# Audio tower on one core: router logits kept with turned sign, one operation for the test of the maximum, two semaphores dropped, second tile's input loaded earlier

## The edit

The logits are kept with turned sign: the centred router weights, which are folded into the output projection, are made with opposite sign, the term from the other projection is multiplied by -1, and the bias is subtracted. The minimum of the turned logits is then the negated maximum, and the exponential is taken with scale -1. The test for the maximum and the product with the row of preferences become one operation. `deviation_ready` and `r_slot` are dropped, and with each the wait for it; `shift_ready["f"]` and `r_row` come after them on the same engine. The second tile's input is issued right behind `c_rw`, ahead of the feed-forward weights, instead of behind all constants.

```diff
+            load_x(1)
             sp.dma_start(c_win_f[:, :, :], w_in).then_inc(w_f, 16)
...
             def t_load_x(m):
-                if not first(m):
+                if not isinstance(m, int) or m > 1:
                     load_x(m)
...
-                        pool.tensor_tensor(out=deviation[:, :], in0=var[k][:, :], in1=rstd[k][:, :],
-                                           op=ALU.mult).then_inc(deviation_ready, 1)
+                        pool.tensor_tensor(out=deviation[:, :], in0=var[k][:, :], in1=rstd[k][:, :], op=ALU.mult)
...
             def r_scatter(m):
-                pool.wait_ge(r_slot, m + 1)
...
-                nc.scalar.activation(r_exp[:, :], lg[:, :], ACT.Exp, bias=neg_max[:, :],
+                nc.scalar.activation(r_exp[:, :], lg[:, :], ACT.Exp, bias=neg_max[:, :], scale=-1.0,
...
-                v.scalar_tensor_tensor(rw_centred[:, :, :], pb1[:, 0:NE].unsqueeze(1).broadcast_to([P, KT, NE]), -1.0 / D,
-                                       c_rw[:, :, :], ALU.mult, ALU.add).then_inc(wtern, 1)
+                v.scalar_tensor_tensor(rw_centred[:, :, :], pb1[:, 0:NE].unsqueeze(1).broadcast_to([P, KT, NE]), 1.0 / D,
+                                       c_rw[:, :, :], ALU.mult, ALU.subtract).then_inc(wtern, 1)
...
-                dve.wait_ge(deviation_ready, m + 1)
-                c.mark(v.tensor_scalar(res_b[:, D:D + NE], pb0[:, QKV1:QKV1 + NE], deviation[:, :], None, ALU.mult))
+                c.mark(v.tensor_scalar(res_b[:, D:D + NE], pb0[:, QKV1:QKV1 + NE], deviation[:, :], -1.0, ALU.mult, ALU.mult))
...
-                c.link(v.scalar_tensor_tensor(lg[:, :], res_m[:, D:D + NE], rstd["b"][:, :], c_rb[:, :], ALU.mult, ALU.add))
-                v.tensor_reduce(neg_max[:, :], lg[:, :], axis=AX.X, op=ALU.max, negate=True).then_inc(r_max, 1)
+                c.link(v.scalar_tensor_tensor(lg[:, :], res_m[:, D:D + NE], rstd["b"][:, :], c_rb[:, :], ALU.mult, ALU.subtract))
+                v.tensor_reduce(neg_max[:, :], lg[:, :], axis=AX.X, op=ALU.min).then_inc(r_max, 1)
...
-                c.link(v.tensor_scalar(best[:, :], lg[:, :], neg_max[:, :], 0.0, ALU.add, ALU.is_ge))
-                c.link(v.tensor_tensor(best[:, :], best[:, :], c_prefer[:, :], ALU.mult))
+                c.link(v.scalar_tensor_tensor(best[:, :], lg[:, :], neg_max[:, :], c_prefer[:, :], ALU.is_equal, ALU.mult))
...
-                v.tensor_copy(slot_now[:, :], slot_f[:, :]).then_inc(r_slot, 1)
+                v.tensor_copy(slot_now[:, :], slot_f[:, :])
```

More of the change, by code:

```diff
@@ L296, in audio_tower @@
             "heads_done", "heads_ready", "heads_transposed", "oT_ready", "y_done", "y_read", "out_ready"))
-        deviation_ready = sem("deviation_ready")
-        (r_max, r_sum, r_onehot, r_ranked, r_read, r_slot, r_scattered) = (sem(f"r_{k}") for k in (
+        (r_max, r_sum, r_onehot, r_ranked, r_read, r_scattered) = (sem(f"r_{k}") for k in (
             "max_ready", "exp_sum_ready", "chosen", "ranks_done", "ranks_read",
-            "slots_ready", "scattered"))
+            "scattered"))
         chains = {k: sem(f"chain_{k}") for k in ("dve_t", "dve_a", "dve_f", "dve_b", "dve_r", "dve_e")}
```

## The computation

```python
def _L1_ffn_ref(hidden_states, router_w, router_b, w1, w2, w3):
    ...
    route = jax.nn.softmax(hidden_states @ router_w + router_b, axis=2)
    max_prob = jnp.max(route, axis=2).reshape(-1, 1)
    max_ind = jnp.argmax(route, axis=2).reshape(-1)
    ...
    for e in range(N_EXPERTS):
        mask = (max_ind == e)[:, None]
        xe = jnp.where(mask, x, 0.0)
        oe = jax.nn.silu(xe @ w1[e]) * (xe @ w2[e]) @ w3[e]
        out = out + jnp.where(mask, oe, 0.0)
    out = out.astype(jnp.bfloat16) * max_prob
```

## Baseline

| | |
|---|---|
| median of 3 executions | 1138.35 us (1131.82 to 1138.77) |
| profiled execution, its own time | 1134.3 us |
| its span | 1132.4 us |
| TensorE matmul, busy | 984.7 us, 87% |
| VectorE, busy | 830.1 us, 73% |
| ScalarE, busy | 716.9 us, 63% |
| GpSimd, busy | 395.9 us, 35% |
| chain that ended last: issue, VectorE, TensorE, GpSimd, DMA | 31%, 26%, 17%, 12%, 6% |
| the same chain, instruction queues of VectorE and GpSimd (DVEq, POOLq) | 1%, 1% |

### Its profile

One profiled execution on the slowest core, in us unless ns is written; L12 is line 12 of the kernel. 1 busy time (PEld: TensorE's weight loads), 2 busy tenths in 40 slices (PEclk: granted clock), 3 DMA queues, 4 the chain that ended last, 5 costly groups with the idle time before them and its releaser, 6 DMA issues.

```text
span 1132.4 us, 31018 instructions
## 1 busy us (share of the span) xinstructions
PE 984.7 (87%) x9414; PEld 775.7 (69%) x9447; DVE 830.1 (73%) x2772; ACT 716.9 (63%) x1901; POOL 395.9 (35%) x1219
## 2 busy tenths in 40 slices
PE   2778898898999999889988898999988788999995
PEld 2656666666666666666666666666666577888885
DVE  2537888888888888888888888888887654555553
ACT  2336777777777777777777777777777532233321
POOL 2012444433444344433344433444344311222222
PEclk9978999999999999999999999999999999999998
DMA  7371111111111111111111111111111541222221
GB/s 235 109 182 35 35 42 43 41 41 45 42 41 48 41 41 58 41 49 41 41 41 41 41 41 46 42 41 48 41 35 44 139 175 34 55 58 60 59 56 40
DMA packets 83622, 67.43 MB, mean 60 GB/s; under 512 B 47549, under 2 KB 73184, under 8 KB 83456
## 3 DMA queue, kind: packets, MB, share of 16 engines
q1 hardware_dynamic: 74160, 51.27, 15.8%
q0 software_dynamic: 3680, 9.38, 2.3%
q10 hardware_dynamic: 5744, 6.29, 2.1%
HBM read 36.69 MB, written 30.53 MB: 59 GB/s over the span
## 4 chain that ended last, share of the span: by engine, by line
issue 31%; DVE 26%; PE 17%; POOL 12%; DMA 6%; ACT 3%; SPq 2%; POOLq 1%; DVEq 1%; ACTq 0%
PE bank_a L622 6%; PE bank_b L622 4%; PE bank_a L625 3%; DMA rel_scores<-rel_tok 3%; POOL routed L592 2%; DMA rel_skew<-rel_scores 2%; DVE f_gate L1367 2%; DVE f_y L1397 2%; PE bank_b L625 2%; DVE kBD_hi L1451 1%; DVE max L1461 1%; DVE f_gate L1396 1%; POOL rstd_b L548 1%; DVE amax_y L1368 1%; DVE stats_t L1258 1%
## 5 line engine op out<-in xcount | busy, mean ns | idle before, releaser
L1273 DVE SCALAR_TENSOR_TENSOR conv_lo<-xT_lo,c_taps,conv_lo 128x248 f32<-128x248 f32 x192 | 90.1, 469 | 19.1 <-ACT conv_hi L1017 19.1
L1215 ACT ACTIVATE e_tanh<-bank_a 128x512 f32<-128x512 f32 x34 | 20.3, 597 | 102.5 <-PE bank_a L622 102.5
L622 PE MATMUL bank_a<-a_xT,c_wq 64*128 64x128 f32 (+1 forms) x512 | 77.2, 294 | 4.8 <-ACT oT L971 1.6
L533 POOL TENSOR_TENSOR var_y<-ssq_y,c_eps 128x1 f32<-128x1 f32 x32 | 9.8, 308 | 197.0 <-ACT f_sq L1146 197.0
L622 PE MATMUL bank_a<-e_xT,w_now 128*128 128x128 f32 x544 | 68.8, 280 | 6.5 <-DVE e_gate L1578 1.4
L622 PE MATMUL bank_a<-c_wv,a_xT 64*64 64x384 f32 (+1 forms) x512 | 74.4, 505 | 0.0
L622 PEld LDWEIGHTS bank_a<-e_xT,w_now 128*128 128x128 f32 x544 | 63.3, 191 | 15.5 <-issue 13.1
L622 PEld LDWEIGHTS bank_a<-a_xT,c_wq 64*128 64x128 f32 (+1 forms) x512 | 64.9, 197 | 12.6 <-ACT oT L971 4.9
L622 PE MATMUL bank_a<-a_xT,c_wk 64*128 64x128 f32 (+1 forms) x512 | 71.6, 287 | 0.0
L622 PE MATMUL bank_a<-c_wo,oT 128*128 128x192 f32 x384 | 67.8, 326 | 0.0
L1078 ACT ACTIVATE p<-bank_a,max 128x62 f32<-128x62 f32 x256 | 55.0, 324 | 18.0 <-DVE max L1337 18.0
(11 more groups left out here) (266 smaller groups left out, 3071.4 us busy)
## 6 DMA issues: line engine op xcount, KB each, us to landing
rel_scores<-rel_tok SPq DMA_DIRECT2D x32, 492.0 KB, 2.6
rel_skew<-rel_scores SPq DMA_DIRECT2D x64, 124.0 KB, 3.0
routed<-pad_rows SPq DMA_DIRECT2D x8, 579.0 KB, 4.6
x_tok<-in_x SPq DMA_DIRECT2D x32, 125.0 KB
e_rest<-routed SPq DMA_DIRECT2D x34, 97.0 KB, 1.9
e_tok<-routed SPq DMA_DIRECT2D x34, 96.0 KB, 2.0
w_sb<-in_w ACTq DMA_DIRECT2D x2, 1152.0 KB, 12.6
w_sb<-in_w ACTq DMA_DIRECT2D x2, 1024.0 KB, 5.6
```

What stands on the lines that cost most here:

```text
L622: return nc.tensor.matmul(dst, lhsT, rhs, start=start, stop=stop)
L1215: nc.scalar.activation(e_tanh[:, :], pa0[:, :], ACT.Tanh, scale=0.5).then_inc(e_tanhr, 1)
L1273: c.mark(v.scalar_tensor_tensor(conv_lo[:, :, :], xT_lo[:, :, k:k + PAIRS], c_taps[:, 0, k:k + 1], conv_lo[:, :, :], ALU.mult, ALU.add))
```

## On the chip

New time over old: 0.9955, so close to no change.

The changed kernel takes 1130.54 us as the median of 20 runs (1126.63 to 1133.41), the kernel before 1136.0 us (20 runs, 1131.82 to 1139.94). The ratio is 0.9955, 95% interval [0.9942, 0.9968]: 5.1 us faster by the ratio, whose interval is 3.6 to 6.6 us (the two medians lie 5.5 us apart). The profiled execution took 1129.78 us, its span is 1127.9 us (1132.4 before).

The account below looks back on a forecast made before the run. The loop's chain of waits was taken to run mostly over VectorE, through the router's test. Savings of 5 (router) + 1 (semaphores) + 2.5 (start) = 8.5 us led from 1138.35 to about 1130 us, range 1123 to 1137.

Parts of the forecast that it names:

- The early input: Program start: second tile's transpose and setup product run in TensorE's idle time, 3.8 us at most; later weights cost about 1; net 2.5 us.
- The merged test: Router in the repeated loop, on VectorE: one operation replaces test and product, removing about 0.22 us a tile, 7 us in 32 tiles.
- the pass-on: Loop: of the router's 7 us, some is lost at the next wait for TensorE, and 5 us are counted.
- The two semaphores: One wait fewer each on VectorE and GpSimd, worth perhaps 1 us in both together.
- the 6 us counted: The prediction's own count for the router's merged test and dropped semaphores together, ratio 0.9947.

## Afterwards

### Why the prediction was right in its time and wrong in one term

The main cause of the measured 5.1 us (1136.0 to 1130.54 us, ratio 0.9955 [0.9942, 0.9968]) is the early load of the second tile's input, which shortens the start; the loop gives next to nothing. In the traces of the kernel before and after, 4.2 of the 4.5 us by which the span is shorter are there at the first router test. The loop of the tiles, where most of the time is spent, turned in 26.54 us before and 26.53 us after, 0.4 us over its steady turns. Whole times divide the gain less sharply: the early load alone gave 2.8 us (0.9 to 4.7), the router's merged test and the dropped semaphores alone 2.3 us (0.2 to 4.3).

- **"The time is about 1130 us, range 1123 to 1137."** Measured 1130.54 us. That it is so close is luck: the forecast started from 1138.35 us, the median of three runs, where twenty runs gave 1136.0 us, and this start, 2.35 us too high, made up for most of a gain that was counted too high. The forecast gain was 8.5 us, the measured one 5.1 us, and it stayed within 1%, as held most likely.
- **"The early input gives 2.5 us net: 3.8 us of idle time less about 1 us of later weights."** Right in mechanism and near in size (3.8 less 1 is 2.8; 2.5 was written). The first attention transpose moved from 31.03 to 28.77 us, by 2.26 us: ScalarE's sums began 1.49 us later, at 25.45 instead of 23.96 us, and ended up holding the transpose. The 3.8 us of idle time less this 1.49 us are 2.3 us, so the sum holds with the delay as measured. With the load alone the kernel gained 2.8 us. The first router test came 4.2 us earlier in the changed kernel (135.27 to 131.11). The further 1.9 us arise behind 77 us, where the granted clock came back to 1.00 sooner (0.56 before and 1.00 after, from 92 to 96 us). Traces of three kernels with the late load have the test at 134.1 to 135.3 us, so over 1 us of this can be scatter; the cause of the further 1.9 us stays open.
- **"The merged test removes 0.22 us a tile, of which 5 us in all reach the end."** The first half was right: the merged test took 0.23 us in place of operations of 0.23 and 0.17 us, and the next operations on VectorE started 0.21 us earlier. The step that failed is the pass-on, the 5 us; 0.4 us came out of the steady turns. It was assumed that an operation on the chain of waits gives back its time but for a small loss at a later wait. The loss was nearly all, and at a nearer place: the maximum of the attention scores, 4 us further on, needs TensorE's scores, and these were ready just as VectorE arrived: 6.58 us after the start of the quantisation step, in both kernels. That path runs from the quantisation factor over ScalarE's rounding and an unbroken run of TensorE products, beside the router's test and not through it. Counted from the same start the maximum began at 6.63 us before and 6.62 us after.
- **What shows the tie.** With one more 0.20 us operation in the old router the turn grew by 0.21 us to 26.76 us. With the operation taken away, it shrank by 0.01 to 0.02 us. With a TensorE product left out, so that the scores were ready 0.8 us sooner, and the old router the undisturbed turns stayed at 26.54 us; with the TensorE path shortened, the merged test and the TensorE work put back elsewhere, it was 26.33 us. Each path alone holds the turn as soon as the other is shorter.
- **"The two semaphores are worth 1 us."** They were not run by themselves. Together with the merged test they gave 2.3 us (interval 0.2 to 4.3) of the 6 us counted, and 0.4 us over the steady turns of the loop in the trace; what each of them gave stays open. Outside the loop one gain goes with the router's part in every trace: the last turn of the pipeline went from 14.81 to 14.42 us. The other turns at both ends vary by 1 to 2 us between traces with the same router, and nothing can be read from them.

### What to carry to other kernels

The chain of waits shows one path. Before an operation on it is credited with its full time, follow the next wait for another engine back along that other engine: if its result is there just as it is needed, the slack is zero, and a shorter operation turns into a wait of the same length. That a wait has no bracket doesn't mean that there is slack: compare the distance between the starts of neighbouring operations with the same pair where nothing blocks, here 0.66 us against 0.86 us. In a loop read the turn from the trace; it is steady to 0.02 us here, while whole times of the same kernel spread over 8 us.

### What was not expected of the hardware

Taking away 1.0 us of TensorE work in each turn made the turn of the changed kernel longer, 27.3 instead of 26.53 us. In the changed kernel without the relative product TensorE's wait for the exponentials was 1.16 us instead of 0.88, and behind it the granted clock fell to 0.50, the lower level of 1.2 GHz, for 2.7 us in each of three turns read; the wait of VectorE for `res_m`, the sum that the router's logits come out of, grew to 1.68 us from 0.80. With four useless products put into that wait the clock stayed at 1.00, the turn was 26.33 us, and the time fell from 1147.7 to 1122.7 us. The length of that wait is not the whole account: the kernel before without the same product had it too, 1.15 us, in a turn of 26.54 us with the clock at 1.00, and only seven of its turns were longer. What makes the clock fall in every turn of one and in a few of the other was not found. The Trainium skill, "TensorE: Matmul & The Clock Gate", Part 1, says that the throttled state is the default and activity releases it, with 1.2 and 2.4 GHz as the two levels; the changed kernel without the product, at 0.50 with the wait left empty and at 1.00 with it filled, agrees.
